# Moving the normalisation of two layer norms from VectorE to GpSimd in an attention and feed-forward kernel

## What was changed

GpSimd makes the normalisation right behind its power, and VectorE no longer does. VectorE's quantisation chain of a feed-forward tile waits for GpSimd's second signal, and the statistics of a later chunk of the first layer norm wait until the chunk before is normalised.

```diff
-for _kind, _at in (("ln", (-1, -1, -1, 0)), ("qx", (0, 0, 0, 1, 1, 1, 2, 2, 2)), ...
+for _kind, _at in (("ln", (-1, -1, -1)), ("qx", (0, 0, 0, 1, 1, 1, 2, 2, 2)), ...
...
-LN_STAT, LN_NORM = (8, 9, 10, 11), (9, 10, 11, 12)
+LN_STAT = (8, 9, 10, 11)
...
 # VectorE, ln_stats
                 dve.wait_ge(ln_link, 2 * (LN_CHUNKS * bn + k) + 1)
+                if not (isinstance(bn, int) and bn == k == 0):
+                    dve.wait_ge(ln_xn, LN_CHUNKS * bn + k)
                 settle(dve)
...
-            def ln_norm(bn, k):
-                dve.wait_ge(ln_rstd, LN_CHUNKS * bn + k + 1)
-                for t in range(2):
-                    a = dve.tensor_scalar(xin[k][:, t, :], xin[k][:, t, :], mv[:, t, 0:1], rstd[:, t:t + 1], ALU.subtract, ALU.mult)
-                a.then_inc(ln_xn, 1)
...
 # VectorE, ffn_chain
-                        else:
-                            dve.wait_ge(sig.rstd, f + 1)
-                            dve.tensor_scalar(st.xn, x, st.mv[:, 0:1], st.rstd, ALU.subtract, ALU.mult).then_inc(st.link, 1)
...
                             dve.wait_ge(st.link, link)
+                            if kind == "qx" and k == 0:
+                                dve.wait_ge(sig.rstd, 2 * f + 2)
...
 # GpSimd, ln_power
                 pool.tensor_tensor(rstd[:, :], rstd[:, :], mhalf[:, :], ALU.pow).then_inc(ln_rstd, 1)
+                pool.wait_ge(ln_rstd, LN_CHUNKS * bn + k + 1)
+                settle(pool)
+                for t in range(2):
+                    a = pool.tensor_scalar(xin[k][:, t, :], xin[k][:, t, :], mv[:, t, 0:1], rstd[:, t:t + 1], ALU.subtract, ALU.mult)
+                a.then_inc(ln_xn, 1)
...
 # GpSimd, ffn_piece
                     pool.tensor_tensor(st.rstd, st.rstd, mhalf[:, 0:1], ALU.pow).then_inc(sig.rstd, 1)
+                    pool.wait_ge(sig.rstd, 2 * f + 1)
+                    settle(pool)
+                    pool.tensor_scalar(st.xn, st.xf, st.mv[:, 0:1], st.rstd, ALU.subtract, ALU.mult).then_inc(sig.rstd, 1)
```

More of the change, by code:

```diff
@@ L118 @@
 CHAIN = {}
-for _kind, _at in (("ln", (-1, -1, -1, 0)), ("qx", (0, 0, 0, 1, 1, 1, 2, 2, 2)), ("qh", (11, 11, 11, 12, 12, 12, 13, 13, 13))):
+for _kind, _at in (("ln", (-1, -1, -1)), ("qx", (0, 0, 0, 1, 1, 1, 2, 2, 2)), ("qh", (11, 11, 11, 12, 12, 12, 13, 13, 13))):
     for _k, _slot in enumerate(_at):
@@ L1221, in _ @@
                 ln_stats(0, k)
-                ln_norm(0, k)
                 if k == 2:
@@ L1272, in ln @@
                 if s.turn:
-                    if slot in LN_NORM:
-                        ln_norm(s.b + 1, LN_NORM.index(slot))
                     if slot in LN_STAT:
```

## The program it belongs to

```python
x = x + attn(_layernorm(x), W_in, b_in, W_out, b_out)      # 8 x 1024 x 256
x = x + ffn(_layernorm(x), w_gate, w_up, w_down)

def _layernorm(x, eps=1e-05):
    m = mean(x, -1); v = var(x, -1)
    return (x - m) / sqrt(v + eps)

def attn(x, ...):                  # 16 heads of 64, causal, rotary q and k
    q, k, v = split(x @ W_in.T + b_in)
    q, k = rope(q), rope(k)
    return softmax(mask(q @ k.T / 8)) @ v @ W_out.T + b_out

def ffn(x, w_gate, w_up, w_down):  # 704 hidden; fp4() rounds blocks of 16 to a 4-bit grid
    h = silu(fp4(x) @ fp4(w_gate).T) * (fp4(x) @ fp4(w_up).T)
    return fp4(h) @ fp4(w_down).T
```

## The kernel as it stood

| | |
|---|---|
| time, median of 3 runs | 3355.28 us (3349.82 to 3358.8) |
| the profiled execution: time, span of its trace | 3359.43 us, 3357.3 us |
| mean granted TensorE clock | 0.971 of full speed |
| busy: TensorE | 3038.2 us (90%) |
| busy: VectorE | 2508.5 us (75%) |
| busy: ScalarE | 1927.8 us (57%) |
| busy: GpSimd | 1734.9 us (52%) |

### Profiler output for the unedited kernel

One profiled execution on the slowest core, in us unless ns is written; L12 is line 12 of the kernel. 1 busy time (PEld: TensorE's weight loads), 2 busy tenths in 40 slices (PEclk: granted clock), 3 DMA queues, 4 the chain that ended last, 5 costly groups with the idle time before them and its releaser, 6 DMA issues.

```text
span 3357.3 us, 74259 instructions
## 1 busy us (share of the span) xinstructions
PE 3038.2 (90%) x21796; PEld 2491.1 (74%) x21796; DVE 2508.5 (75%) x5094; ACT 1927.8 (57%) x4735; POOL 1734.9 (52%) x1932
## 2 busy tenths in 40 slices
PE   4999899998999899998999989999899998999976
PEld 3777677877777777776777777777777877777765
DVE  5666778787777867778677777778767787777787
ACT  3666565655666555665665555665555655665531
POOL 4555555564555554555455464555555564555531
PEclk7999899999999999999999999999999999999987
DMA  7434443433333433333433334333343333433300
GB/s 256 107 104 110 112 110 95 103 105 99 104 91 92 127 95 99 97 94 103 120 97 87 99 97 116 100 91 100 99 109 93 104 104 103 107 94 89 83 2 13
DMA packets 218918, 336.53 MB, mean 100 GB/s; under 512 B 55552, under 2 KB 96512, under 8 KB 218496
## 3 DMA queue, kind: packets, MB, share of 16 engines
q1 hardware_dynamic: 218496, 331.58, 36.3%
HBM read 105.92 MB, written 24.12 MB: 39 GB/s over the span
## 4 chain that ended last, share of the span: by engine, by line
PE 44%; DVE 28%; SPq 14%; issue 8%; DMA 4%; ACT 2%; POOL 1%; DVEq 0%; ACTq 0%; POOLq 0%
PE ps L817 8%; PE ps L692 7%; PE ps L800 7%; PE ps L694 6%; PE ps L693 6%; DVE rot L1091 6%; DVE nmax L1125 5%; SPq L547 4%; SPq L546 4%; SPq L545 4%; PE ps L784 4%; PE ps L785 4%; DVE qtmp L1050 2%; DVE qtmp L1054 2%; DVE h L1054 1%
## 5 line engine op out<-in xcount | busy, mean ns | idle before, releaser
L1309 POOL TENSOR_SCALAR arena<-arena,rinv 128x128 f32<-128x128 f32 (+7 forms) x1024 | 798.3, 780 | 1428.9 <-DVE rinv L1133 1428.0
L949 ACT ACTIVATE arena<-ps,nmax 128x128 f32<-128x128 f32 (+7 forms) x1024 | 767.5, 750 | 683.9 <-DVE nmax L1125 676.2
L1125 DVE TENSOR_REDUCE nmax<-ps 128x1 f32<-128x128 f32 (+7 forms) x1024 | 762.8, 746 | 397.7 <-PE ps L787 380.3
L974 ACT COPY arena<-ps 128x512 f32<-128x512 f32 (+3 forms) x1536 | 694.8, 485 | 445.8 <-PE ps L800 305.7
L800 PE MATMUL ps<-identf,arena 128*128 128x128 f32 x4608 | 688.5, 277 | 10.8 <-ACT arena L974 7.1
L784 PE MATMUL ps<-kh,qs 128*128 128x384 f32 (+5 forms) x1536 | 559.5, 365 | 103.0 <-ACT arena L949 60.7
L817 PE MATMUL ps<-arena,v 128*64 128x256 f32 (+1 forms) x5120 | 556.2, 364 | 0.1
L785 PE MATMUL ps<-kl,qs 128*128 128x384 f32 (+5 forms) x1536 | 528.5, 345 | 0.0
L800 PEld LDWEIGHTS ps<-identf,arena 128*128 128x128 f32 x4608 | 501.9, 143 | 13.6 <-POOL arena L1309 8.1
L817 PEld LDWEIGHTS ps<-arena,v 128*64 128x64 f32 x5120 | 346.0, 137 | 188.9 <-issue 34.2
L784 PEld LDWEIGHTS ps<-kh,qs 128*128 128x128 f32 x1536 | 296.0, 193 | 151.5 <-issue 106.3
(11 more groups left out here) (324 smaller groups left out, 5931.4 us busy)
## 6 DMA issues: line engine op xcount, KB each, us to landing
qs<-rot SPq DMA_DIRECT2D x1024, 64.0 KB, 2.0
kh<-rot SPq DMA_DIRECT2D x1024, 64.0 KB, 2.0
kl<-rot SPq DMA_DIRECT2D x1024, 64.0 KB, 2.0
w_in<-win_split SPq DMA_DIRECT2D x63, 512.0 KB, 3.8
w_v<-wv_split SPq DMA_DIRECT2D x32, 512.0 KB, 3.5
w_out<-wout_split SPq DMA_DIRECT2D x32, 512.0 KB, 3.6
resid<-in_x SPq DMA_DIRECT2D x8, 1024.0 KB, 5.7
mid<-resid SPq DMA_DIRECT2D x28, 256.0 KB, 3.4
```

The source lines that it names most:

```text
L949: act.activation(prob(u, 0, w).rearrange("p (c k) -> p c k", k=chunk), src, ACT.Exp, bias=nmax[:, u % STATS:u % STATS + 1], scale=1.0, acc ...
L974: act.copy(pt_dst(u, j0, nj), ps[:, 4 + tg % 2, 0:nj * P].rearrange("p (j q) -> p j q", q=P)).then_inc(pt_ok, 1)
L1125: dve.tensor_reduce(nmax[:, u % STATS:u % STATS + 1], ps[:, b0:b0 + w // chunk, 0:chunk], axis=AX.XY, op=ALU.max, negate=True).then_inc(ma ...
L1309: pool.tensor_scalar(pr, pr, rinv[:, u % STATS:u % STATS + 1], 1.0, ALU.mult, ALU.mult).then_inc(prob_ok, 1)
```

## Expected

The prediction took the kernel as bound by nothing alone where the change acts. Gains of 19 us (feed-forward) and 5 us (attention layer norm), less 4 us given back, left 20 us: 3335 us, range 3314 to 3359.

## On the chip

Change in run time: +1.4%.

The change makes the kernel slower. It took 3404.11 us (median of 4 runs, 3398.89 to 3414.93) against 3357.04 us of the kernel before (median of 4 runs, 3349.82 to 3362.19). The ratio is 1.0142, 95% interval 1.0111 to 1.0172, so about 47 us are lost. The profiled execution took 3408.28 us, its trace spans 3406.5 us.

A forecast was written before the change was run, and what follows sets the result against it.

The forecast's parts named there:

- What bounds the kernel: Where the change acts, nothing alone: TensorE 44% of the chain of waits, VectorE 28%, SyncE's queue 14%, GpSimd 1%.
- The price on GpSimd: GpSimd gains 120 operations, priced at 479 ns from its 128x256 row: 57 us, an estimate.
- The feed-forward tile: GpSimd's 0.48 us normalisation behind the power ends near 1074.2, before VectorE's start at 1074.43; the rotation starts 0.4 us later.
- What leaves VectorE: 52.0 us of feed-forward normalisations times 0.37 gain 19 us; 55.2 us of attention layer norm, counted a tenth, gain 5.
- The gain itself: Feed-forward 19 us and attention layer norm 5 us, less 4 us for later rotations and probabilities: 20 us.
- The way to a slower end: GpSimd's 28 attention layer norm slots lengthen 1 us each, 64 feed-forward ones 0.5; TensorE waits: 3375 us, slower chance 0.14.

## Looking back

### Why the prediction was wrong

The main cause, outright: GpSimd's normalisation takes 1.22 us, and the prediction priced it at 0.48 us. With the same change, order and waits, and GpSimd's operation made a pair of multiplications of 0.478 us (which leaves the subtraction of the mean out), the kernel took 3343.51 us, ratio 0.9953 to before (0.9937 to 0.9969), where the change itself has 1.0142 (1.0111 to 1.0172). The difference of the ratios, 0.0189 of 3357 us, is 63 us; it goes with 128 x 0.74 = 95 us less on GpSimd.

- What bounds the kernel. The prediction took it as bound by nothing alone, with GpSimd at 1% of the chain of waits and busy for 52% of the span, and thus as room. That average misled for the four slots of the first layer norm in the last step of each batch row. GpSimd has a power, a rotation, a division of probabilities, and now and then a feed-forward or bias operation there. Of the 12.9 us from first to fourth power it was busy for 11.1 and idle for 1.8, and VectorE was busy for 12.5. The change adds two operations of 1.22 us and 0.18 us behind the power, 2.61 us, for each of the three chunks in between: 7.8 us, less the 1.8 us idle, make 6.0. Measured, the 12.9 us became 18.7, of which GpSimd is busy for 18.1 and VectorE for 9.3. The full engine of these slots changed from VectorE to GpSimd. With the first layer norm's part alone the kernel took 3395.26 us, ratio 1.0124 (1.0096 to 1.0151), nearly nine tenths of the whole loss. TensorE's twenty waits for the probabilities in these slots are up to 4.4 us long.
- The price on GpSimd, the step that failed. It is the term that was mis-sized: the prediction took 120 operations at 479 ns, 57 us, and they measured 146.4 us (68.2 + 39.3 + 38.9). The row it was read from has the same shape and type, but multiplies by one per-partition scalar and by 1.0; the moved operation subtracts one and multiplies by another. Measured in this kernel at 128x256: two multiplications with one scalar 0.478 us, with two scalars 0.559 us, addition and multiplication with two 0.552 us, subtraction and multiplication with one 1.149 us and with two 1.218 us. The subtraction makes it long.
- The feed-forward tile, where the normalisation was to end before VectorE asks for it. The timeline of the kernel after has one:

```profile
1084.50 0.57 POOL L1312 TENSOR_TENSOR fstats<-fstats,mhalf 128x1 f32<-128x1 f32 x1
...
1085.26 1.22 POOL L1315 TENSOR_SCALAR qtmp<-xf,fstats 128x256 f32<-128x256 f32 x1 [0.18 <-POOL fstats L1312]
...
1086.45 1.30 POOL L1292 TENSOR_TENSOR rot<-rot 128x512 f32<-128x512 f32 x1
1086.61 0.42 DVE L1046 TENSOR_REDUCE fstats<-qtmp 128x16 f32<-128x256 f32 x1 [0.62 <-POOL qtmp L1315]
1087.06 0.71 DVE L1047 TENSOR_SCALAR fstats<-fstats 128x16 f32<-128x16 f32 x1
```

  The normalisation ends at 1086.48 and VectorE has waited 0.62 us for it. With 0.48 us it would have been done before. Over all tiles the wait is 38.9 us, and 6.7 us with the short operation.
- What leaves VectorE. The prediction took VectorE's part of the chain of waits over its busy time, 0.37, and counted that much of the 52.0 us of feed-forward normalisations as gain. It checked this by the 12.0 us of them that it found in the chain, but 12.0 of 52.0 is 0.23, less than 0.37. And more than half of the 52.0 us was not work: the operation took 402 ns at the least and 929 ns on average. The rest is a wait for a running GpSimd operation, read from the ends: 43 of the 56 began while one ran, and each of these ended 0.15 us behind it. The wait stayed and moved to the next TENSOR_SCALAR in VectorE's order: in the rows above the 128x16 one starts at 1087.06 and ends at 1087.77, 0.02 us behind the rotation (1086.45 + 1.30), and 46 of its 57 instances end 0.03 us behind a GpSimd operation that ran when they began, against 2 before. It took 186 ns on average before, 650 after, and 619 with the short operation. With the feed-forward part alone the kernel took 3374.39 us, ratio 1.0068 (1.0042 to 1.0094): 52.0 us removed from VectorE, 63.1 us of waits and longer operations added.
- The gain itself, 20 us. With operations of the duration that the prediction had assumed the kernel was 16 us faster than before, within 4 us of that sum. So the price of the operation turned the sign. That the two numbers lie so close is in part luck, as the terms don't bear it out one by one: the 52.0 us held more waiting than work, the wait moved on, and in the slots of the first layer norm, where 5 us of gain were counted, first to fourth power took 14.2 us, 1.3 us longer than before in each of the six later batch rows, because GpSimd is full there even with 0.48 us (busy for 13.6 us of them). Where outside these slots the 16 us arise stays open.
- The way to a slower end. The prediction named GpSimd's full slots and TensorE's wait for the probabilities, at 3375 us. That is what happened: TensorE's wait went from 3.6 to 54.3 us. It was priced with 1 us per slot, where the chunk costs 2.61 us, and with a gain of 10 us beside it, and came out 29 us short of the 3404 us. It was held for the less likely outcome.
- The wait of VectorE's statistics for the chunk that GpSimd is still normalising, 57.1 us in all, isn't a cause. With a second set of mean, variance and power it fell to at most 5.8 us, and the kernel took 3398.65 us, ratio 1.0141 (1.0115 to 1.0167).

Of VectorE's wait for a running GpSimd operation the Trainium skill, in SBUF — State Buffer, section "Who interferes with whom", says that the two engines share one port pair, that a `tensor_scalar` of VectorE can take it, and that the one that comes second is blocked for the whole instruction of the first. This case's trace agrees: the 128x16 operation above took 0.71 us and ended 0.02 us behind the rotation.

For elementwise work on GpSimd the Trainium skill, in GPSIMD Engine Reference, section "Elementwise — side-by-side cycle accounting", has about 2.6 cycles per element, measured on a `tensor_tensor`, which reads two tensors; at 1.2 GHz that would be 0.55 us for 256 elements and 2.2 ns for each (an estimate from that page). The moved operation reads one tensor. For such operations the runs here show 0.48 to 0.56 us with multiplications and additions, close to that, but the division of the probabilities took 372 ns at 128x128 and 479 ns at 128x256, 0.84 ns per element, so the closeness at 256 elements says little. With a subtraction in the pair they show 1.15 to 1.22 us. The measurement decides.

### What to carry to other kernels

Price an operation for its new engine from a row with the same pair of operations and the same scalars, not of the same shape alone; where none is in the trace, treat the price as open and ask what twice of it would do. An engine busy for half of the span can be full in the very slots where work is put: list its timeline there, add the new pieces, and see which engine is then the full one. And compare an operation's mean with its least duration before counting it as gain, since the difference may be a wait that the next operation inherits.

### What was not expected of the hardware

On GpSimd a TENSOR_SCALAR of 128x256 in f32 with subtraction and multiplication took 1.218 us, and with addition and multiplication, the scalars in the same places, 0.552 us: 0.67 us for the subtraction alone. Why that is so was not tried, nor whether a subtraction from a constant is as long. A TENSOR_SCALAR of VectorE as small as 128x16 took 0.71 us where it met a running GpSimd operation, four times the 0.17 us that it takes without.
